# Row normalisation of x made inside the embedding stage, two bands of the image at a time

## The chip, the core and the metric

The kernel runs on one core of one Trainium2 chip. The metric is the device time of one execution in microseconds (us): the median of three runs. The engines of the core are named TensorE (PE in the profile, PEld where it loads weights), VectorE (DVE), ScalarE (ACT), GpSimd (POOL) and SyncE (SP); every DMA of this kernel is issued from SP's queue.

## What is computed

x is (4, 64, 128, 128): four images of 64 channels, 128 rows and 128 columns. One metaformer layer is computed, of which this case touches the first lines:

```python
def _ln_c(v, eps=1e-6):
    m = jnp.mean(v, axis=-1, keepdims=True)
    s = jnp.var(v, axis=-1, keepdims=True)
    return (v - m) / jnp.sqrt(s + eps)

x = x + conv_ref(_ln_c(x), ...)
# inside conv_ref
t = x.reshape(b, C0, H * W).transpose(0, 2, 1)
h = t @ w_embed                 # 64 channels -> 128
img = _ln(h, g1, b1)            # over the 128 channels
qkv = img @ w_qkv               # then attention in windows, MLP, projection back
```

So every row of 128 columns of x is normalised for itself, the result is embedded in 128 channels, and each point is normalised again over its channels. After it come windowed attention, an MLP that adds its result to x, and a stage with routed experts over all rows.

## The kernel before

The program runs in stages, and all engines meet at the end of each (`phase_end`: each engine adds to one semaphore and waits for the sum).

*The row normalisation* (called N here) goes over all four images at once, in `STEPS` = 32 steps of `G8` = 8 channel planes, with the image's rows on the partitions. SP loads 512 KB of x (L359), four steps ahead; VectorE takes eight row statistics and aggregates them (`moments`, L947 and L952); GpSimd turns mean and variance into a scale and a bias by four small operations (`ln_small`, L1189 to L1195: add, power, product, sign); ScalarE normalises eight tiles (L797); SP stores them in `xn_d`, a copy in HBM (L392). At its start SP also issues all `n_weights` = 30 weight loads (L366) behind the first four loads of x; TensorE and ScalarE wait for all of them (`s_w`), scale `wqk` and multiply `w_fc2` by `w_out` (L519 to L524, L785 to L790), and ScalarE only then begins to normalise.

*The embedding stage* (A) runs once for each image b, ahead of that image's attention stage and MLP stage. It goes over `NW` = 32 bands of `SS` = 4 rows, 512 points each. SP loads a band of `xn_d` with channels on 64 partitions (L414, 128 KB); two bands share a buffer `xa[:, q]`, one on the upper and one on the lower 64 partitions, and `wemb[:, h]` holds the embedding weights on one half and zeros on the other. For each band TensorE embeds four quarters of 128 points (L536), so that points lie on partitions and channels along the row in one of the four PSUM banks `EA`; VectorE takes the four moments (`moments`, L947, L952); GpSimd makes scale and bias (`ln_small` on 4 columns); ScalarE normalises four quarters into `ihat` (L811); TensorE turns them back (L544) into one of the two banks `TB`; ScalarE stores the turned band in the image `imgT` with gain and bias (L817). TensorE works two bands ahead, in the order of `stages(pe, NW, 8, 3, a_step)`: it embeds band i+2, then turns band i. A float32 matmul stands in the trace as two instructions, a turn as one.

*Names that the change touches.* Semaphores count what is done, and each starts at a value that `start_up` adds (`PE_OWNS`, `ACT_OWNS`, `DVE_OWNS`, `POOL_OWNS`, `SP_OWNS`): a wait for `n + k` with a start of s asks for item n + k - s - 1 at the latest. `a_ld` counts landed loads, `a_e` embedded tiles, `a_mv` moments, `a_rs` scales, `a_nm` normalised tiles, `a_tr` turned tiles, `a_ev` stored ones. `work` is a buffer that all stages share. Each engine takes its instructions in the order in which they stand in its block.

Of the kernel before, what the change touches and what calls it, by code (L numbers as in the profile page):

```python
# [11 lines left out]
P = 128  # L12
# [27 lines left out]
NP = NW // 2  # L40
EDGE = 4
# [77 lines left out]
def build(nc, x, w_embed, g1, b1, w_qkv, conv_w0, conv_b0, conv_w1, conv_b1, w_proj, b_proj, g2, b2,  # L119
# [7 lines left out]
    with ExitStack() as ctx:  # L127
# [3 lines left out]
        def sem(name):  # L131
# [45 lines left out]
        rows_in = work[:, 0:4096].rearrange("p (q t m) -> p q t m", q=4, t=G8)  # L177
        rows_out = work[:, 4096:8192].rearrange("p (q t m) -> p q t m", q=4, t=G8)

        xa = work[:, 0:2048].rearrange("p (q n) -> p q n", q=4)  # L180
        ihat = work[:, 2048:3072].rearrange("p (q n) -> p q n", q=2)
# [32 lines left out]
        EA, TB = bank[0:4], bank[4:6]  # L214
# [7 lines left out]
        n_ld = [sem(f"n_load{i}") for i in range(4)]  # L222
        n_st = [sem(f"n_written{i}") for i in range(4)]
        a_ld = [sem(f"a_load{i}") for i in range(4)]
# [6 lines left out]
        SP_OWNS = {DMA: n_st + s_cat[0] + s_cat[1] + [s_mrow] + c_st + d_st}  # L231
# [12 lines left out]
                   8: [a_e],  # L244
# [8 lines left out]
        n_nm, a_nm, a_ev = sem("n_normed"), sem("a_normed"), sem("a_image")  # L253
# [4 lines left out]
                    2: [s_exp, n_nm, a_ev, c_gl, d_nm],  # L258
                    4: [a_nm],
# [6 lines left out]
        n_bn, n_mv, a_bn, a_mv = sem("n_stats"), sem("n_moments"), sem("a_stats"), sem("a_moments")  # L266
# [5 lines left out]
                    2: [c_xo],  # L272
# [5 lines left out]
        n_ln, n_rs, a_ln, a_rs = sem("n_ln_step"), sem("n_rstd"), sem("a_ln_step"), sem("a_rstd")  # L278
# [3 lines left out]
                     2: [n_rs, a_rs, d_rs],  # L282
# [16 lines left out]
        n_weights = 30  # L299
# [54 lines left out]
        def _(sp):  # L354
# [3 lines left out]
            def n_load(s, q):  # L358
                sp.dma_start(rows_in[:, q], x_rows[bass.ds(s * G8, G8)].rearrange("c h m -> h c m")) \  # L359
                    .then_inc(n_ld[q], DMA)  # L360

            for q in range(4):
                n_load(q, q)

            def load(dst, src):
                sp.dma_start(dst, src).then_inc(s_w, DMA)  # L366


            sp.wait_ge(s_set, 1)
            for h in range(2):  # L370
                load(wemb[C0 * h:C0 * h + C0, h, :], w_embed)
            for h in range(2):
                load(wout[:, C0 * h:C0 * h + C0], w_out)
            load(wpr[:, :], w_proj)
# [9 lines left out]
            for i, v in enumerate((g1, b1, g2, b2, b_proj, b_fc2)):  # L384
                load(cols[:, i:i + 1], v.rearrange("(c o) -> c o", o=1))
# [13 lines left out]
            for q in range(4):  # L399
                n_store(STEPS - 4 + q, q)  # L400
# [953 lines left out]
```

## Time and profile before

| | us |
|---|---|
| median of three runs | 6278.98 (6265.89 to 6281.08) |
| the profiled execution | 6276.12 |
| its span | 6274.3 |
| TensorE busy | 5612.9 (89%) |
| VectorE busy | 4342.1 (69%) |
| ScalarE busy | 3853.0 (61%) |
| GpSimd busy | 3750.5 (60%) |

The profile is one execution as the hardware profiler saw it. Its span runs from the first instruction to the end of the last; around it lie 1.8 us of the execution. Busy shares are averages over stages that have different limits, so the views by stretch and in order of time are the ones to read: a line of the timeline gives the start, the duration, the engine, the line of the kernel, the operation, output and input, the number of instructions merged in it, and in brackets how long the engine had been idle and what ended that. A granted clock of 1.00 is TensorE at 2.4 GHz, 0.50 is 1.2 GHz.

### The profile page before, as it was taken

How to read it: one execution, taken by the hardware profiler on the slowest of the kernel's cores; microseconds unless marked ns; L12 is line 12 of the kernel's file. 1: busy time of each engine (PE TensorE's matmuls, PEld its weight loads, DVE VectorE, ACT ScalarE, POOL GpSimd, SP SyncE). 2: the span in 40 equal slices, each digit the busy share in tenths (PEclk: the TensorE clock that was granted, in tenths of full speed). 3: DMA queues.
4: the chain of work that ended last, by engine and by line, in shares of the span. 5: the costliest groups of instructions: out<-in, count | busy, mean ns of one | idle time of the engine just before them, and what ended most of it. 6: DMA issues, size and time to landing. Idle time of an engine off the chain costs nothing. (4 is left out here: it accounts for less than half of the span.)

```text
span 6274.3 us, 106957 instructions
## 1 busy us (share of the span) xinstructions
PE 5612.9 (89%) x28078; PEld 1977.1 (32%) x28078; DVE 4342.1 (69%) x9217; ACT 3853.0 (61%) x8341; POOL 3750.5 (60%) x6810
## 2 busy tenths in 40 slices
PE   0699999897899999996999998969999989888888
PEld 0322222344222222443222223442222224334443
DVE  4577788554777887445778885547778865477776
ACT  6677777535577777336777774356777763355554
POOL 4677777313777776126777773147777751166666
PEclk9899999999899999998999999989999999899998
DMA  8111111111111111111111111111111111111111
GB/s 224 39 39 39 39 39 39 39 47 37 38 39 39 39 39 31 51 44 36 39 39 39 39 39 40 45 35 41 39 39 39 39 40 43 44 44 41 44 44 31
DMA packets 386492, 278.80 MB, mean 44 GB/s; under 512 B 88721, under 2 KB 352721, under 8 KB 386001
## 3 DMA queue, kind: packets, MB, share of 16 engines
q1 hardware_dynamic: 386000, 273.13, 18.6%
q8 instruction: 201, 3.29, 0.2%
q14 instruction: 291, 2.38, 0.1%
HBM read 86.17 MB, written 50.33 MB: 22 GB/s over the span
## 5 line engine op out<-in xcount | busy, mean ns | idle before, releaser
L984 DVE TENSOR_REDUCE mx<-ps 128x2 f32<-128x1024 f32 x2048 | 2413.4, 1221 | 738.8 <-PE ps L560 730.3
L828 ACT ACTIVATE work<-ps 128x512 f32<-128x512 f32 x4096 | 2227.8, 599 | 721.9 <-PE ps L572 687.7
L572 PE MATMUL ps<-work 98*128 98x512 f16 (+1 forms) x4096 | 1346.9, 385 | 32.4 <-ACT work L828 7.9
L1279 POOL TENSOR_TENSOR cv_acc<-cv_acc,cv_tmp 128x192 f32<-128x192 f32 (+1 forms) x1792 | 1126.5, 629 | 0.0
L582 PE MATMUL ps<-work,vaug 128*20 128x512 f32 x8192 | 1080.5, 599 | 36.5 <-ACT work L828 3.8
L1273 POOL TENSOR_SCALAR cv_tmp<-vT,cw 128x192 f32<-128x192 f32 (+1 forms) x2048 | 893.2, 439 | 319.7 <-POOL cv_acc L1279 319.7
L870 ACT ACTIVATE work<-ps,cols 128x512 f32<-128x512 f32 x512 | 351.8, 687 | 758.8 <-PE ps L678 755.3
L1189 POOL TENSOR_TENSOR lnr<-mv,konst 128x4 f32<-128x4 f32 (+1 forms) x320 | 64.0, 200 | 1135.5 <-DVE mv L952 1107.0
L560 PE MATMUL ps<-work 64*128 64x512 f16 x4096 | 633.3, 388 | 117.1 <-DMA work<-parts 80.2
L572 PEld LDWEIGHTS ps<-work 98*128 98x128 f16 (+1 forms) x4096 | 335.3, 97 | 1183.2 <-ACT work L828 736.1
L738 PE MATMUL ps<-work,att 128*128 128x512 f32 x1024 | 523.1, 653 | 22.9 <-DVE imgT L1154 22.9
L678 PE MATMUL ps<-imgT 128*128 128x512 f32 x1024 | 483.1, 594 | 3.8 <-DVE imgT L1048 3.6
L884 ACT ACTIVATE imgT<-ps,work 128x128 f32<-128x128 f32 x1024 | 291.9, 368 | 313.1 <-PE ps L738 312.9
L1267 POOL TENSOR_SCALAR cv_acc<-vT,cw,cb 128x256 f32<-128x256 f32 x256 | 140.5, 549 | 558.9 <-ACT vT L852 558.9
L947 DVE BATCH_NORM_STATS2 stat<-ps 128x6 f32<-128x128 f32 x1024 | 227.8, 285 | 278.3 <-PE ps L536 145.6
L1191 POOL TENSOR_TENSOR lnr<-lnr,konst 128x4 f32<-128x4 f32 (+1 forms) x320 | 362.8, 1134 | 25.1
L1242 POOL TENSOR_TENSOR parts<-qk_sb,parts 128x512 f16<-128x512 f32 x256 | 296.4, 1158 | 20.5
L592 PE MATMUL ps<-imgT,wqk 128*128 128x512 f32 x512 | 291.6, 653 | 8.0 <-ACTq L295 5.1
L560 PEld LDWEIGHTS ps<-work 64*128 64x128 f16 x4096 | 117.5, 94 | 547.7 <-issue 339.1
L582 PEld LDWEIGHTS ps<-work,vaug 128*20 128x20 f32 x8192 | 147.5, 97 | 439.0 <-ACT work L828 229.8
L536 PE MATMUL ps<-wemb,work 128*128 128x128 f32 x1024 | 146.0, 291 | 149.3 <-DMA work<-xn_scratch 149.3
L738 PEld LDWEIGHTS ps<-work,att 128*128 128x128 f32 x1024 | 193.2, 201 | 272.6 <-issue 211.3
(127 smaller groups left out, 6938.7 us busy)
## 6 DMA issues: line engine op xcount, KB each, us to landing
work<-parts SPq DMA_DIRECT2D x4096, 32.0 KB, 2.0
work<-in_x SPq DMA_DIRECT2D x32, 512.0 KB, 5.5
xn_scratch<-work SPq DMA_DIRECT2D x32, 512.0 KB, 4.3
work<-xn_scratch SPq DMA_DIRECT2D x128, 128.0 KB, 2.6
imgT<-xn_scratch SPq DMA_DIRECT2D x128, 128.0 KB, 2.8
imgT<-in_x SPq DMA_DIRECT2D x128, 128.0 KB, 2.7
x_scratch<-imgT SPq DMA_DIRECT2D x128, 128.0 KB, 2.3
att<-x_scratch SPq DMA_DIRECT2D x32, 512.0 KB, 4.5
```

The source lines that it names most:

```text
L560: mm = pe.matmul(SM[p][:, odd, :], qcat[lo:lo + PAIRS, t.M.q, head(j), P * i:P * i + P], kcat[lo:lo + PAIRS, t.M.q, head(j), :], start=Tru ...
L572: pe.matmul(ST[u % 2], kcat[0:depth_of(j), t.T.q, head(j), P * i:P * i + P], qcat[0:depth_of(j), t.T.q, head(j), :], start=True, stop=True ...
L582: mm = pe.matmul(O[32 * j:32 * j + VW, :], vaug[:, win.v, 2 * (g % 2) + g // 2, j, :], probs[:, (NH * g + j) % 8, :], start=(g == 0), stop ...
L678: pe.matmul(CF[f % 2], fc1[:, P * f:P * f + P], c_mT[:, M.k % 2, :], start=True, stop=True) \
L738: mm = pe.matmul(DY[t % 2][:, h, :], d_xT[:, cur.k, t, :], d_ew[:, 4 * h:4 * h + 4, :].rearrange("p e n -> p (e n)"), start=True, stop=True)
L828: act.activation(probs[:, u % 8, :], ST[u % 2], ACT.Exp).then_inc(s_exp, 1)
L870: act.activation(c_g[:, M.k % 4, f, :], CF[f % 2], ACT.Gelu, bias=BF1[f]).then_inc(c_gl, 1)
L984: dve.tensor_reduce(mx[:, t.M.q % 2, :, 0, 2 * g + p], SM[p], AX.X, ALU.max, negate=True) \
L1191: pool.tensor_tensor(to[:, 1, 0:n], to[:, 0, 0:n], NHALF[:, 0:n], ALU.pow).then_inc(step, 1)
L1242: pool.tensor_tensor(part[:, 1, :], qk_sb[:, :], part[:, 0, :], ALU.subtract).then_inc(s_lo, 1)
L1273: pool.tensor_scalar(tmp[n % 2][cut], src, wgt, 0.0, ALU.mult, ALU.add).then_inc(s_cvc, 1)
L1279: pool.tensor_tensor(acc[cut], acc[cut], tmp[(n - 1) % 2][cut], ALU.add).then_inc(s_cvc, 1)
```

## The change

Stage N goes. Stage A now loads x itself and normalises it, in `NP` = 16 pairs of bands: the first band of a pair has its 64 channels on partitions 0 to 63, the second on 64 to 127. For pair i of an image:

- SP loads the two bands into `xa[:, n % 4]` (`a_load`), four pairs ahead, once GpSimd has normalised the pair that lay there.
- VectorE takes four row statistics of 128 columns and aggregates them (`x_moments`).
- GpSimd makes the reciprocal root by two small operations and normalises four tiles of 128 columns into `xan[:, n % 3]` by `tensor_scalar` with two scalars from memory (`normalise_x`), two pairs ahead of its `embedded_rstd`. It waits for the store out of that buffer three pairs before.
- SP stores the two normalised bands in `xn_d` (`a_store`), which the MLP stage still reads.
- TensorE embeds eight quarters into two banks, `EA[n % 2]`; there are two such sets, where there were four banks before. Its order is: embed pair i+1, turn pair i. It embeds a pair when both ScalarE and VectorE have normalised the pair two before.
- VectorE takes eight moments; GpSimd makes scale and bias on 8 columns (`ln_small`); ScalarE normalises six of the eight quarters and VectorE two (`normalise_embedded`). VectorE's order is: x's moments of pair i+2, normalise pair i-1, moments of pair i. `TB` has two sets of two banks, and ScalarE stores two bands in the image after the turn.

The weights are now loaded behind the first four loads of x in two groups: wemb and the six columns first (`s_we`, 8 loads), for which TensorE and ScalarE wait, then the other 22 (`s_w`). Scaling `wqk` and the product of `w_fc2` and `w_out` have moved to the end of image 0's stage A. The loops of the stage are written out in place of loops on the engines. Phases are counted one lower. The other stages are as they were.

```diff
...
+A_X, A_N, A_H = 4, 3, 2
...
+        xa = work[:, 0:2048].rearrange("p (q n) -> p q n", q=A_X)
+        xan = work[:, 2048:3584].rearrange("p (q n) -> p q n", q=A_N)
+        ihat = work[:, 3584:5632].rearrange("p (q w n) -> p q w n", q=A_H, w=2)
...
-        EA, TB = bank[0:4], bank[4:6]
+        EA, TB = [bank[0:2], bank[2:4]], [bank[4:6], bank[6:8]]
...
-                   8: [a_e],
+                   3: [a_e],
...
-                    4: [a_nm],
...
+                     4: [a_xn],
...
-        n_weights = 30
+        n_weights = 22
...
-            def n_load(s, q):
...
-            def n_store(s, q):
...
+            def load_first(dst, src):
+                sp.dma_start(dst, src).then_inc(s_we, DMA)
...
+            def load_weights():
+                sp.wait_ge(s_set, 1)
...
+                    load_first(wemb[C0 * h:C0 * h + C0, h, :], w_embed)
+                for i, v in enumerate((g1, b1, g2, b2, b_proj, b_fc2)):
+                    load_first(cols[:, i:i + 1], v.rearrange("(c o) -> c o", o=1))
+                load(fc2, w_fc2.rearrange("(f p) n -> p f n", p=P))
...
-                                sp.wait_ge(a_e, b * NW + i + 2)
...
+                def pair_rows(d, i, h):
+                    return d[b * C0:b * C0 + C0, (2 * i + h) * SS:(2 * i + h) * SS + SS, :].rearrange("c y m -> c (y m)")
...
+                def a_load(i):
+                    n = b * NP + i
+                    sp.wait_ge(a_xn, n + 1)
+                    for h in range(2):
+                        sp.dma_start(xa[C0 * h:C0 * h + C0, n % A_X, :], pair_rows(x_rows, i, h)) \
+                            .then_inc(a_ld[n % A_X], DMA)
...
+                def a_store(i):
+                    n = b * NP + i
+                    sp.wait_ge(a_xn, n + 5)
+                    for h in range(2):
+                        sp.dma_start(pair_rows(xn_d, i, h), xan[C0 * h:C0 * h + C0, n % A_N, :]) \
+                            .then_inc(a_st[n % A_N], DMA)
...
+                for i in range(A_X):
+                    a_load(i)
+                if b == 0:
+                    load_weights()
+                for i in range(NP):
+                    a_store(i)
+                    if i + A_X < NP:
+                        a_load(i + A_X)
+                for q in range(A_N):
+                    sp.wait_ge(a_st[q], 2 * DMA * (((b + 1) * NP - q + A_N - 1) // A_N) + DMA)
...
         def _(pe):
...
-            pe.wait_ge(s_w, DMA * n_weights)
...
+            pe.wait_ge(s_we, 8 * DMA)
...
+                def embed(i):
+                    n = b * NP + i
+                    pe.wait_ge(a_xn, n + 5)
+                    pe.wait_ge(a_nm, n + 1)
+                    pe.wait_ge(a_nd, n + 1)
+                    for h in range(2):
+                        for k in range(4):
+                            mm = pe.matmul(EA[n % 2][h][:, P * k:P * k + P], xan[:, n % A_N, P * k:P * k + P],
+                                           wemb[:, h, :], start=True, stop=True)
+                    mm.then_inc(a_e, 1)
...
+                def turn_embedded(i):
+                    n = b * NP + i
+                    pe.wait_ge(a_nm, n + 3)
+                    pe.wait_ge(a_nd, n + 3)
+                    pe.wait_ge(a_ev, n + 1)
+                    for h in range(2):
+                        for k in range(4):
+                            mm = pe.transpose(TB[n % 2][h][:, P * k:P * k + P], ihat[:, n % A_H, h, P * k:P * k + P],
+                                              ident[:, :])
+                    mm.then_inc(a_tr, 1)
...
+                embed(0)
+                for i in range(NP):
+                    if i + 1 < NP:
+                        embed(i + 1)
+                    turn_embedded(i)
+                if b == 0:
+                    pe.wait_ge(s_w, DMA * n_weights)
...
         def _(act):
...
-            act.wait_ge(s_w, DMA * n_weights)
...
-            lookahead(act, STEPS, 4, n_step)
...
+            act.wait_ge(s_we, 8 * DMA)
...
-                lookahead(act, NW, 8, a_step)
...
+                def scaled(n, h, k):
+                    m = lnr[:, n % 2]
+                    return act.activation(ihat[:, n % A_H, h, P * k:P * k + P], EA[n % 2][h][:, P * k:P * k + P],
+                                          ACT.Identity, bias=m[:, 3, 4 * h + k:4 * h + k + 1],
+                                          scale=m[:, 1, 4 * h + k:4 * h + k + 1])
...
+                def normalise_embedded(i):
+                    n = b * NP + i
+                    act.wait_ge(a_rs, n + 3)
+                    act.wait_ge(a_tr, n + 1)
+                    for k in range(4):
+                        scaled(n, 0, k)
+                    act.wait_ge(a_nd, n + 3)
+                    for k in range(2, 4):
+                        a = scaled(n, 1, k)
+                    a.then_inc(a_nm, 1)
...
+                def store_image(i):
+                    n = b * NP + i
+                    act.wait_ge(a_tr, n + 3)
+                    for h in range(2):
+                        a = act.activation(img[:, (2 * i + h) * SS + 1:(2 * i + h) * SS + 1 + SS, 0:W],
+                                           TB[n % 2][h].rearrange("p (y m) -> p y m", y=SS), ACT.Identity,
+                                           bias=B1, scale=G1)
+                    a.then_inc(a_ev, 1)
...
+                for i in range(NP):
+                    normalise_embedded(i)
+                    if i > 0:
+                        store_image(i - 1)
+                store_image(NP - 1)
+                if b == 0:
+                    act.wait_ge(s_w, DMA * n_weights)
...
-            lookahead(dve, STEPS, 4, n_step)
...
-                lookahead(dve, NW, 4, a_step)
...
+                def x_moments(i):
+                    n = b * NP + i
+                    dve.wait_ge(a_ld[n % A_X], 2 * DMA * (n // A_X + 1))
+                    dve.wait_ge(a_xn, n + 3)
+                    moments([xa[:, n % A_X, P * k:P * k + P] for k in range(4)], n % 2, a_xb, a_xs, n, (x_stat, x_mv))
...
+                def embedded_moments(i):
+                    n = b * NP + i
+                    dve.wait_ge(a_e, n + 4)
+                    dve.wait_ge(a_rs, n + 1)
+                    moments([EA[n % 2][h][:, P * k:P * k + P] for h in range(2) for k in range(4)],
+                            n % 2, a_bn, a_mv, n)
...
+                def normalise_embedded(i):
+                    n = b * NP + i
+                    dve.wait_ge(a_rs, n + 3)
+                    dve.wait_ge(a_tr, n + 1)
+                    m = lnr[:, n % 2]
+                    for k in range(2):
+                        a = dve.tensor_scalar(ihat[:, n % A_H, 1, P * k:P * k + P], EA[n % 2][1][:, P * k:P * k + P],
+                                              m[:, 1, 4 + k:5 + k], m[:, 3, 4 + k:5 + k], ALU.mult, ALU.add)
+                    a.then_inc(a_nd, 1)
...
+                for i in range(-2, NP + 1):
+                    if 0 <= i + 2 < NP:
+                        x_moments(i + 2)
+                    if 0 <= i - 1:
+                        normalise_embedded(i - 1)
+                    if 0 <= i < NP:
+                        embedded_moments(i)
...
-            lookahead(pool, STEPS, 4, n_step)
...
-                lookahead(pool, NW, 4, a_step)
...
+                def normalise_x(i):
+                    n = b * NP + i
+                    m, rs = x_mv[:, n % 2], x_rs[:, n % 2]
+                    pool.wait_ge(a_xs, n + 1)
+                    pool.tensor_tensor(rs[:, 0, :], m[:, :, 1], EPS6[:, 0:SS], ALU.add).then_inc(a_xl, 1)
+                    pool.wait_ge(a_xl, 2 * n + 1)
+                    pool.tensor_tensor(rs[:, 1, :], rs[:, 0, :], NHALF[:, 0:SS], ALU.pow).then_inc(a_xl, 1)
+                    pool.wait_ge(a_xl, 2 * n + 2)
+                    pool.wait_ge(a_e, n + 1)
+                    pool.wait_ge(a_st[n % A_N], 2 * DMA * (n // A_N) + DMA)
+                    for k in range(4):
+                        a = pool.tensor_scalar(xan[:, n % A_N, P * k:P * k + P], xa[:, n % A_X, P * k:P * k + P],
+                                               m[:, k, 0:1], rs[:, 1, k:k + 1], ALU.subtract, ALU.mult)
+                    a.then_inc(a_xn, 1)
...
+                def embedded_rstd(i):
+                    n = b * NP + i
+                    pool.wait_ge(a_mv, n + 1)
+                    pool.wait_ge(a_nm, n + 1)
+                    pool.wait_ge(a_nd, n + 1)
+                    ln_small(mv[:, n % 2], lnr[:, n % 2], G8, EPS5, a_ln, 3 * n, a_rs)
...
+                for i in range(-2, NP):
+                    if i + 2 < NP:
+                        normalise_x(i + 2)
+                    if i >= 0:
+                        embedded_rstd(i)
...
```

## Rows read from the trace of the kernel before

**Rows 1.** Busy time by stretch: us, engines (instructions), granted clock, DMA share, GB/s.

```profile
core 0: us, PE busy (x) PEld busy (x) DVE busy (x) ACT busy (x) POOL busy (x), PEclk, DMA share, GB/s
0.00:33.00 33.00, 3.41 (x14) 2.92 (x14) 10.99 (x80) 6.04 (x15) 5.41 (x15) 1.00 0.37 84
33.00:150.00 117.00, 0.00 (x0) 0.00 (x0) 64.10 (x448) 97.48 (x248) 66.95 (x119) 1.00 0.97 269
150.00:234.00 84.00, 53.89 (x384) 47.41 (x384) 40.75 (x256) 67.75 (x160) 52.09 (x131) 0.96 0.18 51
```

**Rows 2.** Timeline, start of the program: start, duration, engine, line, operation.

```profile
1.77 4.23 SPq L359 DMA_DIRECT2D work<-in_x  x4
...
6.04 2.38 SPq L366 DMA_DIRECT2D wemb<-in_L_conv_w_embed  x2
...
20.99 2.33 SPq L366 DMA_DIRECT2D cols<-in_L_conv_b_fc  x5
25.00 0.31 ACT L785 ACTIVATE wqk<-wqk 128x128 f32<-128x128 f32 x1 [21.95 <-DMA cols<-in_L_conv_b_fc]
```

**Rows 3.** Timeline, both ends of the embedding stage of images 0 and 3.

```profile
150.39 0.21 POOL L1206 MEMSET imgT<- 128x136 f32 x1 [6.80 <-SPq L295]
...
234.21 2.04 PE L592 MATMUL ps<-imgT,wqk 128*128 128x512 f32 x2 [1.25 <-ACTq L295]
...
4129.70 0.22 POOL L1206 MEMSET imgT<- 128x136 f32 x1 [20.92 <-SPq L295]
...
4211.77 2.04 PE L592 MATMUL ps<-imgT,wqk 128*128 128x512 f32 x2 [1.25 <-ACTq L295]
```

**Rows 4.** Timeline, one step of stage N: moments, small operations, normalisation.

```profile
43.07 1.64 DVE L947 BATCH_NORM_STATS2 stat<-work 128x6 f32<-128x128 f32 x8 [1.83 <-DMA work<-in_x]
...
44.86 0.66 DVE L952 BATCH_NORM_AGGREGATE mv<-stat 128x2 f32<-128x6 f32 x8
45.61 0.20 POOL L1189 TENSOR_TENSOR lnr<-mv,konst 128x8 f32<-128x8 f32 x1 [1.81 <-DVE mv L952]
...
47.88 0.20 POOL L1195 TENSOR_TENSOR lnr<-lnr,konst 128x8 f32<-128x8 f32 x1
...
48.11 9.34 ACT L797 ACTIVATE work<-work,lnr 128x128 f32<-128x128 f32 x24 [1.02 <-POOL lnr L1195]
```

**Rows 5.** Timeline, one band of image 1's embedding stage in mid-stage.

```profile
1499.88 0.66 PE L544 MATMUL ps<-ident,work 128*128 128x128 f32 x4 [0.52 <-ACT work L811]
...
1500.38 1.06 PE L536 MATMUL ps<-wemb,work 128*128 128x128 f32 x8
1500.38 1.51 ACT L811 ACTIVATE work<-ps,lnr 128x128 f32<-128x128 f32 x4
...
1501.76 0.80 ACT L817 ACTIVATE imgT<-ps,cols 128x512 f32 x1
```

**Rows 6.** Timeline, TensorE early in the same stage, at the half clock.

```profile
1487.31 1.11 PE L544 MATMUL ps<-ident,work 128*128 128x128 f32 x4 [2.84 <-ACT work L811]
...
1488.21 1.91 PE L536 MATMUL ps<-wemb,work 128*128 128x128 f32 x8
```

**Rows 7.** Groups by line and shape: busy us, mean ns | idle before.

```profile
L1035 DVE TENSOR_SCALAR imgT<-ps,lnr 128x128 f32<-128x128 f32 x512 | 174.3, 402 | 37.9 <-POOL lnr L1195 37.9
...
L1191 POOL TENSOR_TENSOR lnr<-lnr,konst 128x4 f32<-128x4 f32 x256 | 257.8, 1007 | 20.1
...
L1267 POOL TENSOR_SCALAR cv_acc<-vT,cw,cb 128x256 f32<-128x256 f32 x256 | 140.5, 549 | 558.9 <-ACT vT L852 558.9
...
L1312 POOL TENSOR_TENSOR imgT<-imgT 128x256 f32<-128x256 f32 x128 | 92.7, 724 | 252.4 <-ACT imgT L884 129.5 <-DVE imgT L1154 122.7
```

**Rows 8.** Timeline and stretch, TensorE at the beginning of image 0's embedding stage.

```profile
154.37 4.96 PE L536 MATMUL ps<-wemb,work 128*128 128x128 f32 x24 [125.26 <-DMA work<-xn_scratch]
...
161.76 0.86 PE L544 MATMUL ps<-ident,work 128*128 128x128 f32 x4 [2.43 <-ACT work L811]
...
160.00:170.00 10.00, 6.39 (x41) 6.21 (x42) 5.08 (x32) 7.84 (x20) 6.47 (x17) 0.83 0.20 61
```

More of the change, by code:

```diff
@@ L221, in build @@
         s_w, s_fc, d_w = sem("weights"), sem("mlp_weights"), sem("expert_weights")
[L222 to L224 removed]
+        s_we = sem("embedding_weights")
+        a_ld = [sem(f"a_load{i}") for i in range(A_X)]
+        a_st = [sem(f"a_written{i}") for i in range(A_N)]
         s_cat = [[sem(f"cat_heads{2 * h}_{i}") for i in range(CATQ)] for h in range(2)]
@@ L384, in _ @@
-            for i, v in enumerate((g1, b1, g2, b2, b_proj, b_fc2)):
-                load(cols[:, i:i + 1], v.rearrange("(c o) -> c o", o=1))
-            for f in range(NF):
-                load(cols[:, 10 + f:11 + f], b_fc1[P * f:P * f + P].rearrange("(c o) -> c o", o=1))
-            def n_store(s, q):
-                sp.wait_ge(n_nm, s + 3)
-                settle(sp)
-                sp.dma_start(xn_d[bass.ds(s * G8, G8)].rearrange("c h m -> h c m"), rows_out[:, q]) \
-                    .then_inc(n_st[q], DMA)
@@ L515, in _ @@
             start_up(pe, PE_OWNS)
-            pe.wait_ge(s_w, DMA * n_weights)
             pe.wait_ge(s_id, 2)
-            for f in range(NF):
-                mm = pe.transpose(bank[0][:, P * f:P * f + P], fc2[:, f, :], ident[:, :])
-            mm.then_inc(s_f2t, 1)
-            pe.wait_ge(s_f2e, 1)
-            for f in range(NF):
-                pe.matmul(bank[1][:, C0 * f:C0 * f + C0], fc2T[:, f, :], wout[:, 0:C0], start=True, stop=True)
-            pe.matmul(bank[2][:, 0:6], wout[:, :], cols[:, 0:6], start=True, stop=True).then_inc(s_w2o, 1)
@@ L942, in _, with moments @@
             dve.drain().then_inc(s_set, 1)
-            def moments(tiles, k, stats_sem, moments_sem, n):
+            def moments(tiles, k, stats_sem, moments_sem, n, to=(stat, mv)):
                 for t, tile in enumerate(tiles):
-                    a = dve.bn_stats(stat[:, k, t, :], tile)
+                    a = dve.bn_stats(to[0][:, k, t, :], tile)
                 a.then_inc(stats_sem, 1)
@@ L951, in moments @@
                 for t in range(len(tiles)):
-                    a = dve.bn_aggr(mv[:, k, t, :], stat[:, k, t, :])
+                    a = dve.bn_aggr(to[1][:, k, t, :], to[0][:, k, t, :])
                 a.then_inc(moments_sem, 1)
-            def n_step(cur, nxt):
-                if nxt:
-                    dve.wait_ge(n_ld[nxt.k], DMA * nxt.fill)
-                    dve.wait_ge(n_rs, nxt.i + 1)
-                    moments([rows_in[:, nxt.k, t, :] for t in range(G8)], nxt.k % 2, n_bn, n_mv, nxt.i)
```

192 lines of the change are left out of this document (57 added, 135 removed).

## The prediction

> **What bounds the kernel now.** I began with the page's utilisation in 40 slices, where TensorE is at nine tenths nearly everywhere and stands at zero in the first slice only; then asked for busy time in stretches [rows 1]; then for the order of events at the start and at the two ends of an embedding stage [rows 2, 3]; then for the rhythm inside both stages [rows 4 to 6]. The first 150 us belong to the row normalisation. From 0 to 33 hardly anything runs: ScalarE can't start before the last of the 30 weights has landed at 25.0 [rows 2]. From 33 to 150 the DMA engines are 97% busy at 269 GB/s [rows 1]: that stretch is bound by the round trip of x, in and out. In the embedding stage that follows (150.4 to 234.2, [rows 3]) the DMA is at 0.18 and ScalarE at 68 of 84 us: a band costs it 1.51 + 0.80 us [rows 5], and 32 of them make 70 us of the 84; the rest is the fill of 4 us until the first load has landed [rows 8] and a slow beginning. So the stage that goes is a DMA stage, and the stage that takes up its work had room on the DMA queue but not on the path from engine to engine. That path is what has to be priced.
>
> **The change, part by part.** All the terms are set against the profiled execution: 6276.1 us, of which 6274.3 are its span; it lies 2.9 under the median of the three runs.
>
> *Removed:* everything up to 150.4, and the DMA reads of the normalised copy.
>
> *One pair in the steady state.* Two chains can set its period P.
>
> (1) The chain from one pair to the next. GpSimd's four small operations on 8 columns take 45.61 to 48.08 = 2.47 us [rows 4]. Then VectorE normalises two quarters: its row gives 402 ns for one, and 174.3/512 = 0.34 between two, so 0.34 + 0.34 = 0.68 until it can go on [rows 7]. Only then, in VectorE's order, come the moments of the next pair: eight statistics and eight aggregates, 43.07 to 45.52 = 2.45 [rows 4]. Signals: 0.03 from GpSimd on, 0.1 to 0.15 back to it. Sum 2.47 + 0.68 + 2.45 + 0.18 = 5.8 us.
>
> (2) The chain over two pairs, since the embedded tiles lie in two sets of banks. GpSimd 2.47; ScalarE six quarters, 1.51 + 2 x 0.35 = 2.2; TensorE turns pair i-1 and embeds pair i+1; VectorE's moments 2.45; signals 0.4. That is 7.5 plus TensorE's burst. At the full clock a band is 0.50 (from turn to embedding) and 1.06 [rows 5], at the half clock 0.90 and 1.91 [rows 6], so a pair's burst is about 2.9 or 5.5 us (the last embedding's tail, 0.16, counted once). Per pair that is (7.5 + 2.9)/2 = 5.2 or (7.5 + 5.5)/2 = 6.5.
>
> GpSimd itself has per pair the 2.47, then for x one sum and one power on four columns (0.28 + 1.08, [rows 7] for the power with its signal), and four `tensor_scalar` of 128x128 with two scalars from memory. The trace has none of that size. The nearest row is the same form at 256 columns, 549 ns [rows 7]; as an upper end I take the two-input operation at 256 columns, 724 ns; as a lower end the fixed 200 ns of its smallest operations [rows 4]. I take 0.40, because 128 columns fewer must save something from 549 and the fixed part can't fall under 200. Then GpSimd needs 2.47 + 0.1 + 1.36 + 1.6 = 5.5 a pair (4.7 to 6.8): just hidden behind chain (1). x's moments (four statistics and aggregates, about 1.3 us by half of [rows 4]) fall into VectorE's wait for GpSimd and cost nothing as long as the loads are four ahead.
>
> So P is 5.8 with TensorE at 2.4 GHz throughout, 6.5 with it at 1.2. TensorE's burst of 2.9 leaves a pause of 2.9 in each period of 5.8. In the trace of before a pause of 2.43 us at the start of this very stage (159.33 to 161.76) took the clock down: 160:170 shows 0.83 [rows 8]; with TensorE at work again it came back, and the stage as a whole stands at 0.96 [rows 1]. I expect it to fall in about every second pair and to come back during the longer burst that follows, which leaves less pause. A slow burst delays its chain by up to 2 x (6.5 - 5.8) = 1.4 us, one that recovers half way by half of it. I take P = 6.1, with 5.8 and 6.5 as ends.
>
> The Trainium skill, "TensorE: Matmul & The Clock Gate", section on HAM oscillation, says that a kernel which waits between short bursts is throttled anew each time and starts each burst at half clock. By that rule alone every burst would be slow and the period would be the upper end; the pause in this trace agrees that one gap is enough, and it can't show how often.
>
> *Ends of the stage, images 1 to 3.* First load lands 4.0 after the start [rows 3, 8]; x's moments 1.4; then GpSimd's normalisation 3.0; embedding at the half clock 3.7; moments 2.5; small operations 2.5; signals 0.4: 17.5 to the end of the first pair's small operations. Then 15 P. Then ScalarE 2.2, turn 1.9, two image stores 1.5, signals and the phase's end 0.5: 6.1. With P = 6.1 that is 115.1. Before, the stage took 83.8 at image 0 (150.4 to 234.2) and 82.1 at image 3 (4129.7 to 4211.8), the first and the last of four [rows 3]. With their mean, 83.0, this is +32.1 for each image, +96.3 for three.
>
> *Image 0.* The eight x loads go out first (4 us at about half a us each: all 30 weights took 17.3, [rows 2]), then the weights; VectorE, GpSimd and SP start at 1.8. The first eight weights end about 12.5 (the two embedding weights took 2.4 and six columns some 0.47 each, [rows 2], plus 1.7 to land), so pair 0's small operations end near 21.3. SP then issues the remaining weights until about 22.9 (their whole list took 6.04 to 23.3, [rows 2]), and behind them in its queue stand the store of pair 0 and the load of pair 4. GpSimd's fourth normalisation waits for that store's buffer, until about 26, and stands in front of pair 1's small operations: they end near 30.4 and not 27.4, 3 us lost once. Then 14 P = 85.4, the tail 5.7, and the preparation of weights (transposes, products, copies: 25.0 to 29.4 before, [rows 2]) which comes now at the end in full, 4.3. That gives 125.8 against 234.2: -108.4.
>
> *Elsewhere* no instruction changes; the following stages read the same copy, whose last store is issued three pairs before the stage ends.
>
> *Sum:* -108.4 + 96.3 = -12.1, and +59 us for each us on P (3 x 15 + 14). That is 6264 on the profiled execution and 6267 on the median; between the two I write 6265, and the rivals' times are given from the same point, 6277.
>
> **Rivals.**
> (a) TensorE stays at full clock and chain (1) alone counts, P = 5.8: -30, 6247. For it: before, the clock held 1.0 through TensorE's pauses of 0.52 us in mid-stage [rows 5]. Against it: the new pauses are over five times as long.
> (b) Every burst is slow, P = 6.5: +11, 6288, no change to speak of.
> (c) Slower: GpSimd becomes the bound. The four `tensor_scalar` cost more than I take, and as they stand in GpSimd's queue ahead of the small operations that all the others wait for, each 0.1 us on one of them is 0.4 on P once they pass 0.54. The total passes 0.3% over before at P = 6.65, which is 0.68 each. At the upper end, 0.724, P is 2.47 + 0.1 + 1.36 + 2.9 = 6.8 and each stage's fill, with three such normalisations in front of the first small operations, 3.4 longer: -12 + 43 + 14 = +45, 6322. For it: no row of before has this size, and VectorE runs beside it. Against: the row of the same form at twice the width is at 549 [rows 7].
> The Trainium skill, "GPSIMD Engine Reference", section 4.1, advises VectorE for elementwise work, two-input operations being about twice as slow on GpSimd and one-input ones roughly as fast; that is the rule behind (c). The trace shows 549 for its one-input form of 256 columns and 724 for two inputs, and the change uses the former.
> (d) The removed stage's 150 us don't come back, because the DMA binds the new stage as well: 0.5 MB a pair in 6.1 us is 86 GB/s against the 269 that was reached [rows 1]. I give it nothing of its own.
>
> **How the numbers follow.** Forecast (P 5.95 to 6.4): 0.5. (a): 0.22. (b): 0.13. (c): 0.13. Something not priced here: 0.02. A difference of 0.3%, 19 us, is about what a measurement of this kernel can tell. Faster by more is (a) and the part of the forecast with P under 6.02, 0.17: together 0.39. Slower by more is (c): 0.13. The rest, 0.48, is within 0.3%. The forecast's own range is 6256 to 6283; to leave out no more than two tenths it runs from 6235, below (a), to 6310, into (c).
>
> **What would show it.** The first matmul of the attention stage at 126 instead of 234; 115 us from the start to the end of images 1 to 3's stage; in it, GpSimd 5.5 us busy of 6.1 a pair, VectorE's idle time ended by GpSimd's small operations, a granted clock between 0.6 and 0.9. I am wrong in chain (1) if VectorE isn't waiting for GpSimd, wrong about the clock if it shows 1.0 in mid-stage, and (c) holds if GpSimd has no idle time there. The biggest single uncertainty is the price of the 128-column `tensor_scalar`; the next is how often the clock falls.

## The result and the profile after

The changed kernel takes 6312.66 us in the median against 6278.03 for the kernel before on the same chip: a ratio of 1.0055, 95% interval 1.0041 to 1.007. It is slower by about 35 us. The forecast was 6265 and the range ended at 6310. Rival (c), GpSimd as the bound, is what came.

The profiled execution took 6308.69 us, its span 6306.9 against 6274.3 before (+32.6). First the timeline at the ends of the embedding stage, the rows that answer to [rows 3]: the first attention matmul of image 0, then both ends of the stage for image 3.

```profile
136.27 1.45 PE L603 MATMUL ps<-imgT,wqk 128*128 128x512 f32 x2 [0.90 <-ACTq L298]
...
4123.30 0.22 POOL L1227 MEMSET imgT<- 128x136 f32 x1 [20.91 <-SPq L298]
...
4252.38 1.19 PE L603 MATMUL ps<-imgT,wqk 128*128 128x512 f32 x1 [1.92 <-ACTq L298]
```

Attention of image 0 starts at 136.3 in place of 234.2: 97.9 us gained. Image 3's stage takes 129.1 in place of 82.1. Images 1 and 2, read in the same way, take 128.9 and 129.1 in place of 84.1 and 83.2, so three images lose 137.6 together. The net is +39.7. The attention and MLP stages moved by under 1 us in all, and the experts' stage, from its first weight load to the end of the span, was 6 us shorter (811.9 for 818.3). Nothing in that stage was changed, and over the profiled executions of all the kernels here it lies anywhere from 812 to 838, so small differences are read from the embedding stages, not from the span of one execution.

Next the busy time by stretch (columns as in [rows 1]) in the steady state, once in image 0 and once in image 1.

```profile
30.00:114.00 84.00, 53.81 (x293) 51.53 (x293) 48.08 (x304) 42.47 (x96) 78.99 (x121) 0.75 0.30 73
1400.00:1490.00 90.00, 57.59 (x312) 54.97 (x312) 52.17 (x331) 44.55 (x103) 84.49 (x129) 0.75 0.28 68
```

The fifth busy time is GpSimd's: 79.0 of 84.0 and 84.5 of 90.0 us busy. In the stage before it had 52 of 84 [rows 1]. All other engines have a third of the stretch or more to spare. The DMA share is 0.30, which settles rival (d). One period, from the timeline of image 0, shows how the others wait for it:

```profile
36.14 0.20 POOL L1218 TENSOR_TENSOR lnr<-mv,konst 128x8 f32<-128x8 f32 x1
36.42 1.66 POOL L1220 TENSOR_TENSOR lnr<-lnr,konst 128x8 f32<-128x8 f32 x1
...
38.59 0.20 POOL L1235 TENSOR_TENSOR work<-work,konst 128x4 f32<-128x4 f32 x1
38.67 2.20 ACT L799 ACTIVATE work<-ps,lnr 128x128 f32<-128x128 f32 x6 [3.39 <-POOL lnr L1224]
38.67 0.73 DVE L990 TENSOR_SCALAR work<-ps,lnr 128x128 f32<-128x128 f32 x2 [2.55 <-POOL lnr L1224]
...
39.98 3.12 POOL L1242 TENSOR_SCALAR work<-work 128x128 f32<-128x128 f32 x4
...
43.07 0.20 POOL L1218 TENSOR_TENSOR lnr<-mv,konst 128x8 f32<-128x8 f32 x1
```

From one L1218 to the next are 6.93 us, and GpSimd fills them: 2.45 for the embedded tiles' small operations (36.14 to 38.59), 1.39 for x's (to 39.98), 3.09 for the four `tensor_scalar` (to 43.07). No line of GpSimd has a bracket: the view shows no wait of it. ScalarE shows 3.39 and VectorE 2.55 us of idle time ended by GpSimd's L1224. The 6.93 repeats from pair to pair. It ends only where no x is left to normalise, in the last two periods of a stage (image 1):

```profile
1489.63 0.20 POOL L1224 TENSOR_TENSOR lnr<-lnr,konst 128x8 f32<-128x8 f32 x1
...
1493.06 0.20 POOL L1218 TENSOR_TENSOR lnr<-mv,konst 128x8 f32<-128x8 f32 x1 [3.23 <-DVE mv L966]
...
1495.34 0.20 POOL L1224 TENSOR_TENSOR lnr<-lnr,konst 128x8 f32<-128x8 f32 x1
...
1501.42 0.20 POOL L1224 TENSOR_TENSOR lnr<-lnr,konst 128x8 f32<-128x8 f32 x1
```

There GpSimd waits for VectorE (3.23) and the period is 5.71: chain (1) of the prediction, already visible in this trace. The 6.08 after it is chain (2): VectorE's next moments wait 0.29 us for an embedding that took 2.67.

The four instructions, grouped by line and shape, stand beside GpSimd's other `tensor_scalar` groups:

```profile
L1313 POOL TENSOR_SCALAR cv_tmp<-vT,cw 128x192 f32<-128x192 f32 x1536 | 648.1, 426 | 210.8 <-POOL cv_acc L1319 210.8
L1313 POOL TENSOR_SCALAR cv_tmp<-vT,cw 128x256 f32<-128x256 f32 x512 | 245.2, 479 | 105.4 <-POOL cv_acc L1319 105.4
L1242 POOL TENSOR_SCALAR work<-work 128x128 f32<-128x128 f32 x256 | 199.8, 793 | 9.0 <-DMA xn_scratch<-work 2.4
L1307 POOL TENSOR_SCALAR cv_acc<-vT,cw,cb 128x256 f32<-128x256 f32 x256 | 140.6, 549 | 562.2 <-ACT vT L866 562.2
```

With half the columns L1242 takes 793 ns where L1307 takes 549. L1307 multiplies and adds; L1242 subtracts and multiplies. Either the operation is dear, or something dear went on beside it.

### The profile page after: what moved, and what is told of

Same layout as the page of the kernel before. It is cut to its first block and busy times, and to the rows that moved or that the text cites. A ratio compares the mean times of both kernels' runs of the same rounds, so it can differ in the third digit from the quotient of the medians.

```text
span 6306.9 us, 104639 instructions
## 1 busy us (share of the span) xinstructions
PE 5700.8 (90%) x28078; PEld 2069.3 (33%) x28078; DVE 4362.1 (69%) x9345; ACT 3706.8 (59%) x7957; POOL 3891.6 (62%) x6810
## 3 DMA queue, kind: packets, MB, share of 16 engines
q8 instruction: 207, 3.39, 0.2%
## 5 line engine op out<-in xcount | busy, mean ns | idle before, releaser
L1218 POOL TENSOR_TENSOR lnr<-mv,konst 128x4 f32<-128x4 f32 (+1 forms) x224 | 45.0, 201 | 1020.5 <-DVE mv L966 1020.5
L1307 POOL TENSOR_SCALAR cv_acc<-vT,cw,cb 128x256 f32<-128x256 f32 x256 | 140.6, 549 | 562.2 <-ACT vT L866 562.2
L799 ACT ACTIVATE work<-ps,lnr 128x128 f32<-128x128 f32 x384 | 140.9, 462 | 288.8 <-POOL lnr L1224 288.7
L1282 POOL TENSOR_TENSOR parts<-qk_sb,parts 128x512 f16<-128x512 f32 x256 | 296.4, 1158 | 20.5
L1220 POOL TENSOR_TENSOR lnr<-lnr,konst 128x4 f32<-128x4 f32 (+1 forms) x224 | 287.5, 1284 | 17.6
L1183 DVE SCALAR_TENSOR_TENSOR work<-ps,work 128x128 f32<-128x128 f32 x512 | 175.4, 343 | 156.7 <-PE ps L749 136.0
```

The lines of the kernel that those rows point to most:

```text
L1183: ins = dve.scalar_tensor_tensor(out=s, in0=y, scalar=g, in1=s, op0=ALU.mult, op1=ALU.add)
L1282: pool.tensor_tensor(part[:, 1, :], qk_sb[:, :], part[:, 0, :], ALU.subtract).then_inc(s_lo, 1)
```

## The experiments

**Prices.** Theory 1: the operation itself costs this much. Rival: the neighbours (DMA, VectorE) slow it, or a fixed cost of two scalars from memory does. The run adds, ahead of image 0's stage, the same instruction with other operations and widths. No other engine computes meanwhile; x and the weights are being loaded.

```diff
+            for j in range(4):
+                a = pool.tensor_scalar(at(j), ident[:, :], u, w, ALU.subtract, ALU.mult)
+            for j in range(4):
+                pool.tensor_scalar(at(4 + j), ident[:, :], u, w, ALU.mult, ALU.add)
...
+            for j in range(4):
+                pool.tensor_scalar(at(16 + j), ident[:, :], u, w, ALU.add, ALU.mult)
...
+            for j in range(2):
+                pool.tensor_scalar(at(24 + 2 * j, 2 * P), at(2 * j, 2 * P), u, w, ALU.subtract, ALU.mult)
...
+            for j in range(4):
+                a = pool.tensor_scalar(at(32 + j, 64), at(j, 64), u, w, ALU.subtract, ALU.mult)
...
+                a = dve.tensor_scalar(work[:, 10752 + P * j:10752 + P * j + P], ident[:, :], u, w, ALU.subtract, ALU.mult)
```

> The changed kernel with a row of GpSimd tensor_scalar instructions put ahead of image 0's stage, nothing else running: 128x128 float32, four of each form: subtract then mult, mult then add, mult then add of a constant, subtract then mult by a constant, add then mult, mult then mult, all with two scalars from memory unless said; then subtract-mult and mult-add at 256 columns and subtract-mult at 64; then subtract-mult at 128 columns on VectorE. In the changed kernel subtract-mult at 128 columns took 792 ns, mult-add at 256 took 549. Theory 1 (the pair of operations is what costs): subtract-mult 0.79 us at 128 columns here too and well over 1 us at 256, mult-add 0.40 to 0.45 at 128 and 0.55 at 256. Theory 2 (a fixed cost of each instruction with two scalars, whatever its operations): all forms with two scalars between 0.7 and 0.8 at 128. Theory 3 (company: the other engines or the DMA slow GpSimd down in the stage): subtract-mult at about 0.4 here.

The timeline of GpSimd, with VectorE's row behind it; the duration is that of all instructions of the line together (the last number), and line numbers are those of this run's own kernel:

```profile
4.36 3.13 POOL L1239 TENSOR_SCALAR work<-ident,konst 128x128 f32<-128x128 f32 x4 [2.39 <-DVEq L957]
7.48 1.75 POOL L1242 TENSOR_SCALAR work<-ident,konst 128x128 f32<-128x128 f32 x4
...
13.39 1.74 POOL L1248 TENSOR_SCALAR work<-ident,konst 128x128 f32<-128x128 f32 x4
...
16.84 2.43 POOL L1253 TENSOR_SCALAR work<-work,konst 128x256 f32<-128x256 f32 x2
19.25 1.10 POOL L1255 TENSOR_SCALAR work<-work,konst 128x256 f32<-128x256 f32 x2
20.32 2.26 POOL L1257 TENSOR_SCALAR work<-work,konst 128x64 f32<-128x64 f32 x4
...
22.61 1.11 DVE L973 TENSOR_SCALAR work<-ident,konst 128x128 f32<-128x128 f32 x4 [18.40 <-POOL work L1257]
```

With no other engine at work, subtract and multiply (L1239) takes 3.13 us for four, as in the changed kernel (3.12). So VectorE doesn't slow it. Multiply and add (L1242) takes 1.75, add and multiply (L1248) 1.74: two scalars from memory aren't dear, and neither is the place of the addition. Nor is it the DMA: its share was 0.71 in the first four, but 0.46 and 0.48 in these two cheap forms and only 0.20 in the dear form at 256 columns (L1253). The forms not shown agree: subtract and multiply by a constant 2.81 for four, multiply twice 1.75, multiply and add a constant 1.42. With subtract, 64, 128 and 256 columns take 0.57, 0.78 and 1.21 us each, 3.3 to 3.4 ns a column; with multiply and add, 128 and 256 take 0.44 and 0.55, 0.9 ns a column. A fixed part of some 0.3 us is common to both. What is dear is `subtract` in a `tensor_scalar` on GpSimd. VectorE does the dear form in 1.11 for four, 2.8 times as fast. The Trainium skill, "GPSIMD Engine Reference", section 4.1, rates one-input elementwise work on GpSimd as roughly line-rate; for this one-input form the run says otherwise, and the measurement decides.

**Multiply and add in the stage.** If the price is the cause, the same normalisation written as scale and bias (two more small operations on four columns, as for the embedded tiles) must give the time back.

```diff
+                    ln_small(m, rs, SS, EPS6, a_xl, 3 * n, a_xd)
...
-                                               m[:, k, 0:1], rs[:, 1, k:k + 1], ALU.subtract, ALU.mult)
+                                               rs[:, 1, k:k + 1], rs[:, 3, k:k + 1], ALU.mult, ALU.add)
```

> GpSimd normalises x by mult then add in place of subtract then mult; for that it makes the bias too, with the same four small operations as for the embedded pair (two more on 4 columns, 0.56 us a pair). Theory 1 (the form costs): each tensor_scalar falls from 0.79 to 0.40 to 0.45, GpSimd's pair from 6.93 to 2.47 + 1.85 + 1.7 + 0.3 = 6.3 us, and with some 62 pairs on the path the time falls by about 40 us, to 6273. Theory 2 (a fixed cost of the instruction): they stay at 0.79, the pair takes 7.5 us and the time rises by 35, to 6348.

Measured: 6268.8, ratio to before 0.9982 (0.9968 to 0.9995). The changed kernel's 0.55% loss is gone, and a small gain is left. The stages of images 1 to 3 take 117.0, 116.5 and 117.1 (129 in the changed kernel) and image 0's attention starts at 125.0. The period is 6.08 in most pairs:

```profile
1419.37 0.20 POOL L1219 TENSOR_TENSOR lnr<-mv,konst 128x8 f32<-128x8 f32 x1
...
1423.75 1.73 POOL L1241 TENSOR_SCALAR work<-work 128x128 f32<-128x128 f32 x4
...
1425.44 0.20 POOL L1219 TENSOR_TENSOR lnr<-mv,konst 128x8 f32<-128x8 f32 x1
```

No bracket on GpSimd again: it is still the bound, only less so, since the two new operations (0.56) took part of the 1.38 saved. This one edit removes the loss, so the price was its cause and not a companion of it.

**x normalised by ScalarE.** With GpSimd relieved altogether, the forecast's own two chains should be seen: a floor of 5.8, and longer periods when TensorE bursts at the half clock.

```diff
+                def normalise_x(i):
...
+                        a = act.activation(xan[:, n % A_N, P * k:P * k + P], xa[:, n % A_X, P * k:P * k + P],
+                                           ACT.Identity, bias=rs[:, 3, k:k + 1], scale=rs[:, 1, k:k + 1])
...
-                        a = pool.tensor_scalar(xan[:, n % A_N, P * k:P * k + P], xa[:, n % A_X, P * k:P * k + P],
-                                               m[:, k, 0:1], rs[:, 1, k:k + 1], ALU.subtract, ALU.mult)
```

> ScalarE normalises x (four quarters with scale and bias, as in the stage that was removed) and GpSimd only makes scale and bias by its four small operations. GpSimd's pair falls to 2.47 + 1.85 + 0.3 = 4.6 us, ScalarE's rises to 1.55 + 2.2 + 1.47 = 5.2 plus gaps. Theory (GpSimd's own work is the bound of the changed kernel, and behind it stands the chain that was forecast): the period falls from 6.93 to between 5.8 (chain from pair to pair with VectorE) and 6.5 (half clock in every TensorE burst), 6.1 in the middle; over some 62 pairs that is 27 to 70 us less, about 6261. Rival (the round between the engines is the bound, not GpSimd's work): the period stays near 6.9 and the time within 10 us of 6313.

Measured: 6262.02, ratio 0.9971 (0.9954 to 0.9988); stages 113.2, 112.4, 112.6. The timeline of image 1 (L539 turns a pair, L528 embeds one, L1239 ends a pair's small operations):

```profile
1420.14 0.20 POOL L1239 TENSOR_TENSOR lnr<-lnr,konst 128x8 f32<-128x8 f32 x1
...
1422.63 1.09 PE L539 MATMUL ps<-ident,work 128*128 128x128 f32 x8 [3.30 <-ACT work L800]
...
1423.56 1.95 PE L528 MATMUL ps<-wemb,work 128*128 128x128 f32 x16
1423.57 0.20 POOL L1233 TENSOR_TENSOR lnr<-mv,konst 128x8 f32<-128x8 f32 x1 [1.43 <-DVE mv L981]
...
1428.34 1.97 PE L539 MATMUL ps<-ident,work 128*128 128x128 f32 x8 [2.83 <-ACT work L800]
...
1430.10 2.52 PE L528 MATMUL ps<-wemb,work 128*128 128x128 f32 x16
...
1431.55 0.20 POOL L1239 TENSOR_TENSOR lnr<-lnr,konst 128x8 f32<-128x8 f32 x1
...
1437.74 0.20 POOL L1239 TENSOR_TENSOR lnr<-lnr,konst 128x8 f32<-128x8 f32 x1
```

Now GpSimd waits for VectorE (1.43). From 1420.14 to 1431.55 lie two periods of 5.7. The slow turn and embedding at 1428.34 (1.97 and 2.52 us; the fast ones take 1.09 and 1.95) are followed by a period of 6.19. The mean of an image is 5.91 to 5.98, so the rival, a period that stays near 6.9, is out.

**Embedding ahead of the turn.** That a slow burst *causes* the longer period was so far only a sequence in time. Taking the turn out of chain (2) tests it.

```diff
                 embed(0)
+                embed(1)
                 for i in range(NP):
-                    if i + 1 < NP:
-                        embed(i + 1)
+                    if i + 2 < NP:
+                        embed(i + 2)
                     turn_embedded(i)
```

> The kernel of the run before this one (ScalarE's two free quarters and VectorE's share as they were, GpSimd relieved of x) with one edit in TensorE's order: embed pairs 0 and 1, then embed pair i+2 ahead of turning pair i, where it was embed pair i+1, then turn pair i. The embedding of a pair no longer stands behind the turn of the pair before. Theory: the periods above 5.70 in the run before came from chain (2) whenever TensorE's burst ran at the half clock; without the turn in that chain it is at most (7.5 + 3.7)/2 = 5.6, under chain (1). Then the period is 5.7 in nearly every pair though the granted clock still falls, the stages of images 1 to 3 take about 109.5 in place of 112.7, and the time falls by about 0.25 x 62 = 15 us, to some 6247. Rival: the long periods have another cause than TensorE's bursts (ScalarE's order, DMA landing): then they stay, mean period 5.9 to 6.0, and the time stays at 6262.

Measured: 6240.47, ratio 0.9945 (0.9928 to 0.9962), the fastest kernel of this study, with stages of 109.5, 109.3 and 110.2. Timeline, one slow burst and what follows:

```profile
1430.83 0.20 POOL L1240 TENSOR_TENSOR lnr<-lnr,konst 128x8 f32<-128x8 f32 x1
...
1433.38 3.43 PE L528 MATMUL ps<-wemb,work 128*128 128x128 f32 x16 [3.06 <-ACT work L801]
...
1436.55 0.20 POOL L1240 TENSOR_TENSOR lnr<-lnr,konst 128x8 f32<-128x8 f32 x1
...
1436.79 0.73 DVE L1006 TENSOR_SCALAR work<-ps,lnr 128x128 f32<-128x128 f32 x2 [1.31 <-POOL lnr L1240]
1437.43 1.68 DVE L977 BATCH_NORM_STATS2 stat<-ps 128x6 f32<-128x128 f32 x8
...
1439.98 0.20 POOL L1234 TENSOR_TENSOR lnr<-mv,konst 128x8 f32<-128x8 f32 x1 [1.43 <-DVE mv L982]
...
1442.26 0.20 POOL L1240 TENSOR_TENSOR lnr<-lnr,konst 128x8 f32<-128x8 f32 x1
```

The clock still falls (this embedding takes 3.43, to 1436.81; others take 2.02), but the moments that need it, at 1437.43, start right behind VectorE's share and show no wait for it: the periods are 5.72 and 5.71. These lines are chain (1): small operations, share, moments, small operations. In each image all but two of 15 periods lie between 5.70 and 5.72, and the mean is 5.73 to 5.75. So the half clock cost the order of the run before about 0.2 us a pair, and chain (1) is the floor. The rival's long periods are gone.

**The work dealt out by the measured prices.** VectorE normalises x, GpSimd keeps small operations only, ScalarE takes all eight embedded quarters, TensorE's order as in the run before.

```diff
+                    for k in range(4):
+                        a = dve.tensor_scalar(xan[:, n % A_N, P * k:P * k + P], xa[:, n % A_X, P * k:P * k + P],
+                                              m[:, k, 0:1], rs[:, 1, k:k + 1], ALU.subtract, ALU.mult)
...
-                    for k in range(4):
-                        scaled(n, 0, k)
-                    act.wait_ge(a_nd, n + 3)
-                    for k in range(2, 4):
-                        a = scaled(n, 1, k)
+                    for h in range(2):
+                        for k in range(4):
+                            a = scaled(n, h, k)
```

> The changed kernel with the work dealt out by the prices that the runs have shown: x is normalised by VectorE (subtract and multiply, 0.34 each, 1.36 a pair), GpSimd keeps only the small operations (two for x, four for the embedded tiles), ScalarE normalises all eight embedded quarters, and TensorE embeds pair i+2 ahead of turning pair i. Chain (1), in which VectorE's share of the embedded tiles stood ahead of its next moments, is gone. Loads per pair: GpSimd 2.47 + 1.36 + 0.2 = 4.0, VectorE 1.25 + 1.36 + 2.45 and gaps = 5.2, ScalarE 2.9 + 1.47 = 4.4; chain (2) is (7.5 + 0.7 + 2.0 to 3.7)/2 = 5.1 to 5.95. Theory: the period is 5.2 to 5.7, stages of images 1 to 3 100 to 108 us, and the time 6225 to 6245, faster than the kernel before by 0.5 to 0.9%. Rival 1: VectorE's order (x's moments, x's normalisation, moments of the embedded tiles) puts x's work in front of the moments for which the others wait, and the period stays at 5.8 or above: 6260 or more. Rival 2: VectorE waits for GpSimd's two small operations of x in the middle of its order, 1.4 us a pair, and the period is 6.5 or more: 6290.

Measured: 6249.6, ratio 0.9955 (0.994 to 0.997); stages 111.2, 110.8, 111.8. Faster than the kernel before, as expected in sign, but short of the forecast of 6225 to 6245. Timeline, image 1 and the start of image 0:

```profile
1424.29 3.76 PE L525 MATMUL ps<-wemb,work 128*128 128x128 f32 x16 [4.19 <-ACT work L796]
...
1428.08 1.68 DVE L956 BATCH_NORM_STATS2 stat<-ps 128x6 f32<-128x128 f32 x8 [2.54 <-PE ps L525]
...
1430.64 0.20 POOL L1214 TENSOR_TENSOR lnr<-mv,konst 128x8 f32<-128x8 f32 x1 [3.52 <-DVE mv L961]
```

```profile
27.59 0.87 DVE L956 BATCH_NORM_STATS2 work<-work 128x6 f32<-128x128 f32 x4 [7.74 <-DMA work<-in_x]
```

Periods alternate between 4.66 and 6.5 to 7.3: VectorE waits for the embedding (2.54), GpSimd for VectorE (3.52). Two such periods, 11.97, are one turn of chain (2) at the half clock, 5.98 a pair, the upper end that the expectation gave; neither rival names it. The mean period of images 1 to 3 is 5.68 to 5.80, since the last three of a stage sum to no more than 15.4. That 4.66 lies under 5.70 agrees with chain (1) having been the floor, though this run changed more than that chain. At image 0 there is a loss of rival 1's kind, once: VectorE's moments of x, one pair further ahead here, wait 7.74 us for a load that stands behind the weights in SP's queue: the first period there is 12.58.

**VectorE's moments ahead of its share.** The run in which embedding goes first, with one edit, to take VectorE's two quarters out of chain (1).

```diff
-                    if 0 <= i - 1:
-                        normalise_embedded(i - 1)
                     if 0 <= i < NP:
                         embedded_moments(i)
+                    if 0 <= i - 1:
+                        normalise_embedded(i - 1)
```

> The kernel with TensorE's order changed (embed pair i+2, then turn pair i; ScalarE normalises x) with one more edit, in VectorE's order: the moments of pair i now stand ahead of VectorE's share of normalising pair i-1, where they stood behind it. Theory (chain 1 is what holds the period at 5.70 there): the share, 0.73 us with its signal, leaves chain (1), which falls to 2.5 + 2.45 + 0.15 = 5.1, and enters chain (2), where the bank is now free 2.45 + 0.73 = 3.2 after the small operations in place of 2.2: (2.45 + 3.2 + 2.0 to 3.4 + 2.6 + 0.2)/2 = 5.2 to 5.9. The period should be 5.2 to 5.9, 5.5 in the mean, ScalarE with 5.4 us a pair nearly full; 62 x 0.2 = 12 us less, some 6228. Rival 1: the period stays at 5.70, because what holds it is not VectorE's order but something both kernels share (the trips through semaphores, ScalarE): 6240. Rival 2: chain (2) at the half clock decides in most pairs, period 5.9 or more: 6250.

Measured: 6307.73, ratio 1.0046 (1.0025 to 1.0068): slower than before, by the two ratios 1.0% or 63 us above the kernel it was made from, and far past the 6250 of rival 2. Timeline, image 1:

```profile
1427.08 2.02 PE L528 MATMUL ps<-wemb,work 128*128 128x128 f32 x16 [2.64 <-ACT work L801]
...
1429.14 1.68 DVE L977 BATCH_NORM_STATS2 stat<-ps 128x6 f32<-128x128 f32 x8 [1.69 <-PE ps L528]
...
1431.53 0.70 DVE L1006 TENSOR_SCALAR work<-ps,lnr 128x128 f32<-128x128 f32 x2
...
1432.27 0.81 ACT L801 ACTIVATE work<-ps,lnr 128x128 f32<-128x128 f32 x2 [1.03 <-DVE work L1006]
...
1433.18 3.75 PE L528 MATMUL ps<-wemb,work 128*128 128x128 f32 x16 [3.20 <-ACT work L801]
```

ScalarE's last two quarters wait for VectorE's share (`a_nd`); the share now stands behind the moments of the *next* pair, which wait for that pair's embedding. So embedding, moments, share, two quarters and the following embedding stand in one line: 2.06 + 2.39 + 0.74 + 0.91 = 6.1 from 1427.08 to 1433.18, and 7.8 at the half clock (periods are 6.09 to 8.09). Two pairs no longer overlap in the two sets of banks. So the run doesn't test chain (1): another chain took its place. The expectation had priced the share at 0.73 in chain (2) and left out what stood ahead of it in VectorE's queue.

## Why the prediction was wrong

**The failed step** is the price of the 128-column `tensor_scalar` on GpSimd. I took 0.40 from the row of "the same form at 256 columns", with 0.724 as the upper end. It measured 0.78. The argument by width held: multiply and add at 128 columns is 0.44. The argument by form did not: the form I called the same multiplies and adds, and no `tensor_scalar` on GpSimd in the trace before has a subtract. The one subtract that it has there is a two-input operation, L1282 in the changed kernel's lines, beside a two-input addition (the trace before shows the same 1158 and 730 ns for both):

```profile
L1282 POOL TENSOR_TENSOR parts<-qk_sb,parts 128x512 f16<-128x512 f32 x256 | 296.4, 1158 | 20.5
...
L1319 POOL TENSOR_TENSOR cv_acc<-cv_acc,cv_tmp 128x256 f32<-128x256 f32 x256 | 186.9, 730 | 0.0
```

That is 2.3 ns a column for the subtract and 2.9 for the addition (the types differ), so this row gave no warning. Another did: the power of four columns takes 1.0 us where the sum of eight takes 0.20 [rows 4, 7], which shows that a price on GpSimd can hang on the operation. The unknown was the operation inside this instruction, so the upper end should not have been a row of another operation without an allowance for it.

**The sum with that term.** GpSimd's pair is 2.45 + 1.39 + 3.09 = 6.93, where I had 5.53: the four `tensor_scalar` took 1.49 more and the small operations 0.09 less. So the pair was not hidden behind chain (1) but was the bound. Over 15 periods the mean is 6.78 to 6.80 in images 1 to 3 (the last two are free of x), 0.7 over the 6.1 forecast: 3 x 15 x 0.7 = 31 us. The fill to the first pair's small operations took 20.8 to 21.3 in these images for 17.5, as three such normalisations stand ahead: 10.5 in all. Image 0's 14 periods take 95.9 for 85.4: 10.5. Pair 1 of image 0 was 1.3 later, and that image's end 1.4 shorter. That is 52 of loss over the forecast, from -12 to the +40 of the stages; the later stages, 7 us shorter in that execution, bring it to +33. In the medians of eight executions the difference is 34.6, and no trace shows where those 5 us beside the stages' 40 lie.

**Right** were the other terms. Image 0's wait for the store's buffer came, with its place in GpSimd's queue:

```profile
26.12 3.12 POOL L1242 TENSOR_SCALAR work<-work 128x128 f32<-128x128 f32 x4 [2.42 <-DMA xn_scratch<-work]
```

It is a wait of 2.42, and pair 1's small operations end at 31.7 for 30.4 forecast. The tail was 6.2 for 6.1. Image 0's end, tail and weights together, was 8.65 for 10.0: the preparation of weights took 4.8 for 4.3, but began while the last image stores still ran. Chain (1) is 5.70 for 5.8, seen in three kernels. The clock fell as forecast, to 0.75 in the changed kernel's stretches and 0.87 from 1400 to 1470 of the run with ScalarE. In that run, of the 56 bursts that embed one pair, 33 took the 1.95 us of the full clock, 9 over 3 and 14 between: not quite every second one is slowed, near the forecast, and the mean period is 5.94 for the 6.1 taken. In the changed kernel itself 59 of 62 such bursts took 2.4 us or more, so there "every second pair" was too few. The Trainium skill, "TensorE: Matmul & The Clock Gate", section on HAM oscillation, would have every burst start throttled; the changed kernel's trace nearly agrees (59 of 62 slowed), the run with ScalarE does not (23 of 56). In the changed kernel's steady state the fallen clock costs nothing, since GpSimd's 6.93 lies over both chains.

The two runs that remove the subtract from GpSimd, at 6268.8 and 6262.0, stand where the forecast of 6265 had put the change. For the first that is in part luck: its period of 6.08 is GpSimd's own work and not the chain that was to give 6.1.

One sum in the account of what bounds the kernel before is off: 32 bands of 1.51 + 0.80 are 74 us, not 70, and ScalarE was busy for 67.75 [rows 1]. No term of the forecast rests on it.

**Rival (c)** named the mechanism, the place and the decision point (0.68 each) and gave 6322, 45 us over before, at 0.724. At 0.78 the stages cost 40: the period is no longer than at (c)'s price, 6.8 in the mean, because the last two pairs of a stage carry no x, and image 0's longer fill was mostly hidden. The decision point left out the longer fill that the same paragraph prices at 3.4 a stage; with it the total passes 0.3% near 0.63. Its chance of 0.13 was too small for a term that carried 0.4 on the period per 0.1 and had no row of its own.

What stays open: why the granted clock falls in one pair and not in the next. No run tried it.

## What to carry to other kernels

A row prices an instruction only if the arithmetic operation agrees along with engine, instruction, shape and operands: here neither the multiply and add of the same instruction nor the subtract of another one told the price. Where none agrees, the upper end belongs well above the nearest row, and the rival that rests on it deserves a larger chance. On GpSimd write a normalisation as scale and bias, not as subtract and multiply, or give it to an engine that has time. Before reordering an in-order engine's work, list what stands ahead of the moved instruction and what *that* waits for: a share of 0.7 us moved behind a wait cost 63 us.

## What the runs showed that I had not expected

`tensor_scalar` with `subtract` on GpSimd costs 3.3 ns a column (float32, 128 partitions) against 0.9 with multiply and add: 0.78 against 0.44 us at 128 columns, 1.21 against 0.55 at 256, while VectorE takes 0.28 at 128. A two-input subtract on GpSimd isn't dear in the same way: 1.16 us at 512 columns, with float16 output. The length of TensorE's pause alone doesn't tell whether the burst after it is slow: in the run with ScalarE, 3.30 us lie ahead of the fast turn at 1422.63 (granted clock 1.00 from 1422 to 1424) and 2.83 ahead of the slow one at 1428.34 (0.50 from 1428 to 1430).
